# One-head attention in a graph network: VectorE adds the gathered rows to PSUM in place of TensorE's identity product and ScalarE's copy

**Profiler page.** One profiled execution on the slowest core, in us unless ns is written; L12 is line 12 of the kernel. 1 busy time (PEld: TensorE's weight loads), 2 busy tenths in 40 slices (PEclk: granted clock), 3 DMA queues, 4 the chain that ended last, 5 costly groups with the idle time before them and its releaser, 6 DMA issues. The chain is left out here.

```text
span 10155.6 us, 175588 instructions
## 1 busy us (share of the span) xinstructions
PE 7254.1 (71%) x39927; PEld 5986.6 (59%) x39928; DVE 6733.2 (66%) x14267; ACT 2567.9 (25%) x8516; POOL 6623.8 (65%) x6493
## 2 busy tenths in 40 slices
PE   4954444438888677775667888868888788778887
PEld 3954444437777555553445666656666666656666
DVE  6864445454444699997666887876666666676666
ACT  2620000011111100003663111134333343334433
POOL 0058888857777177774554766627777677757776
PEclk7976666655555799998998888879988999989998
DMA  4345555552222377775552333324444444434444
GB/s 134 73 87 96 94 96 96 95 121 82 81 81 79 73 245 247 246 247 164 174 173 76 95 93 95 94 71 156 152 154 149 138 156 153 154 123 161 156 150 148
DMA packets 773348, 1335.73 MB, mean 132 GB/s; under 512 B 159701, under 2 KB 498049, under 8 KB 732449
## 3 DMA queue, kind: packets, MB, share of 16 engines
q1 hardware_dynamic: 476080, 880.56, 26.4%
q0 software_dynamic: 297072, 453.23, 19.3%
HBM read 1063.69 MB, written 270.46 MB: 131 GB/s over the span
## 5 line engine op out<-in xcount | busy, mean ns | idle before, releaser
L2010 POOL DMA_INDIRECT T<-gather_d,srci x1260 | 1227.7, 974 | 674.3 <-issue 380.6
L907 POOL DMA_INDIRECT added_d<-T,slots x832 | 1301.4, 1564 | 283.5 <-issue 235.2
L2010 POOL DMA_INDIRECT LG<-gather_d,srci x1248 | 1224.6, 981 | 380.3 <-issue 378.8
L1213 POOL DMA_INDIRECT T<-wide_d,srci x832 | 853.1, 1025 | 462.7 <-issue 246.2
L975 DVE TENSOR_TENSOR T<-T,PS 128x129 f32 (+1 forms) x2930 | 757.3, 285 | 503.9 <-PE PS L2066 480.2
L1000 POOL DMA_INDIRECT T<-gather_d,srci x832 | 799.0, 960 | 347.4 <-issue 253.3
L825 PE MATMUL PS<-T 128*128 128x128 f32 x1664 | 422.1, 434 | 787.7 <-DVE T L864 787.7
L2139 DVE TENSOR_TENSOR_SCAN T<-T,PS 128x512 f32<-128x512 f32 x624 | 796.2, 1276 | 143.9 <-issue 100.6
L825 PEld LDWEIGHTS PS<-T 128*128 128x128 f32 x1664 | 361.3, 320 | 844.4 <-DVE T L864 844.4
L1620 POOL DMA_INDIRECT T<-gather_d,srci x624 | 622.1, 997 | 353.7 <-issue 182.9
L2053 PE MATMUL PS<-T 128*128 128x128 f32 x5016 | 763.7, 300 | 91.2 <-DVE T L2146 90.9
(11 more groups left out here) (326 smaller groups left out, 16327.1 us busy)
## 6 DMA issues: line engine op xcount, KB each, us to landing
T<-quads_d SPq DMA_DIRECT2D x315, 1024.0 KB
T<-edge_rows_d SPq DMA_DIRECT2D x210, 512.0 KB
edge_rows_d<-T SPq DMA_DIRECT2D x208, 512.0 KB, 2.8
onehot_t_d<-T SPq DMA_DIRECT2D x208, 256.0 KB, 3.4
T<-onehot_t_d SPq DMA_DIRECT2D x208, 256.0 KB
H<-onehot_t_d SPq DMA_DIRECT2D x208, 256.0 KB
T<-gather_d,srci POOLq DMA_INDIRECT x2716, 2.5
T<-in_ea SPq DMA_DIRECT2D x832, 36.0 KB
```

Of the source, the lines that this page charges most:

```text
L907: gp.indirect_dma_start(added_d[u][:, :], bass.IndirectOffsetOnAxis(ap=slots[:, k:k + 1], axis=0), part(OUT[r], u), None, compute_op=ALU.a ...
L1213: gp.indirect_dma_start(part(R[n % deep], u, width), None, table[:, :], bass.IndirectOffsetOnAxis(ap=srci[:, k:k + 1], axis=0)).then_inc(r ...
L2010: gp.indirect_dma_start(part(R[n % DEEP], u), None, gather_d[:, :], bass.IndirectOffsetOnAxis(ap=srci[:, k:k + 1], axis=0)).then_inc(rows_ ...
```

**Timings so far.**

| what | value |
|---|---|
| median of 3 runs | 10164.51 us |
| the profiled execution | 10157.51 us |
| its span | 10155.6 us |
| TensorE matmul busy | 7254.1 us (71%) |
| VectorE busy | 6733.2 us (66%) |
| ScalarE busy | 2567.9 us (25%) |
| GpSimd busy | 6623.8 us (65%) |
| DMA, mean rate | 132 GB/s |

**Reference program.**

```python
xl = (x @ Wl + bl).reshape(n, heads, c)
xr = (x @ Wr + br).reshape(n, heads, c)
ee = (e_attr @ We).reshape(-1, heads, c)
m = xl[src] + xr[dst] + ee
m = jnp.where(m > 0, m, NEG * m)                # NEG = 0.2
alpha = _seg_softmax(jnp.einsum('ehc,hc->eh', m, att), dst, n)
out = jax.ops.segment_sum(alpha[:, :, None] * xl[src], dst, num_segments=n)
```

**Patch.** The third product leaves TensorE's sum, and ScalarE's copy is left out. VectorE waits for the bank and for the four gathered tiles, and adds the two with one `tensor_tensor` from PSUM and SBUF into the buffer `M`. It then signals `laid`, which frees the bank. GpSimd's first refill of the buffers waits on `logits_made` instead of `products_made`.

```diff
@@ gpsimd
                         if BATCH <= n < HOLD:
-                            gp.wait_ge(products_made.h, products_made.done(n - BATCH))
+                            gp.wait_ge(logits_made.h, logits_made.done(n - BATCH))
@@ tensor, logits
                         for u in range(GROUP):
-                            T_.matmul(part(bank(r % 2), u), part(OT[r % RING], u), T2[:, bass.ds(bs[u] * DIM, DIM)], start=False, stop=False)
-                        for u in range(GROUP):
-                            pe.wait_ge(rows_in[r % DEEP][u].h, rows_in[r % DEEP][u].at(32 * j + (16 * (r // DEEP) + 16)))
-                            last = T_.matmul(part(bank(r % 2), u), ident[:, :], part(R[r], u, both)[:, 0:DIM], start=False, stop=u == GROUP - 1)
+                            last = T_.matmul(part(bank(r % 2), u), part(OT[r % RING], u), T2[:, bass.ds(bs[u] * DIM, DIM)], start=False, stop=u == GROUP - 1)
                         last.then_inc(products_made.h, 1)
@@ scalar, slot
-                        if not tail:
-                            act.wait_ge(products_made.h, products_made.done(n))
-                            act.wait_ge(logits_made.h, logits_made.done(n - 2))
-                            S_.activation(M[r % 2], bank(r % 2), ACT.Copy).then_inc(laid.h, 1)
@@ vector
-                    for s in (logits_made, hots_made, added):
+                    for s in (logits_made, laid, hots_made, added):
                         s.lead(dve)
-                    def reduce(n, r):
+                    def reduce(n, j, r):
                         m = M[r % 2]
-                        dve.wait_ge(laid.h, laid.done(n))
+                        dve.wait_ge(products_made.h, products_made.done(n))
+                        for u in range(GROUP):
+                            dve.wait_ge(rows_in[r % DEEP][u].h, rows_in[r % DEEP][u].at(32 * j + (16 * (r // DEEP) + 16)))
+                        c.link(V.tensor_tensor(split(m), split(bank(r % 2)), split(R[r], both)[:, :, 0:DIM], ALU.add))
+                        dve.sem_inc(laid.h, 1)
                         c.link(V.scalar_tensor_tensor(m, m, 0.2, m, ALU.mult, ALU.max))
```

More of the change, by code:

```diff
@@ L1723, in _ @@
                 def _(act):
-                    laid.lead(act)
                     def slot(j, r, first=False, tail=False):
-                        n = j * HOLD + r
-                        if not tail:
-                            act.wait_ge(products_made.h, products_made.done(n))
-                            act.wait_ge(logits_made.h, logits_made.done(n - 2))
-                            S_.activation(M[r % 2], bank(r % 2), ACT.Copy).then_inc(laid.h, 1)
                         if r % BATCH == 4 and (not first or r > BATCH):
@@ L1829, in slot @@
                         if not tail:
-                            reduce(n, r)
+                            reduce(n, j, r)
                         m, mr = n - LAG, r - LAG
@@ L1843, in _ @@
                     with dve.Fori(1, trips) as j:
-                        c.open(j - 1, 120)
+                        c.open(j - 1, 120 + HOLD)
                         for r in range(HOLD):
```

**After the run.** Slower: a run takes 1.2% more time than it did.

The changed kernel takes 10293.07 us (median of 4 runs, 10290.68 to 10295.84) beside 10167.24 us of the kernel before (median of 4): 126 us more, a ratio of 1.0123 with a 95% interval of 1.0107 to 1.0139. The profiled execution after took 10295.09 us, its span 10293.1 us.

A forecast was written before the change was run, and what follows sets the result against it. The prediction took VectorE's own chain to set most of the stage's time: 10164.5 us, plus 166 for the add with its waits and signal, minus 73 of old waits, gives 10258; it predicted 10255 us, 8 in 10 between 10222 and 10305.

The forecast's parts named there:

- VectorE's chain sets the stage: In the changed stage, VectorE's own work, links and issue take 932 of 1000 us, 5.36 us per group.
- The relief gives back at most 81 us, most of it taken: Dropping the identity product and ScalarE's copy returns at most VectorE's waits for the copy, 0.39 us per group; 73 us counted.
- The add costs 0.80 us per group, with its waits and signal.: VectorE's new 128x512 add, with four more waits and a signal, lengthens its chain by 166 us in all.
- The sum: Whole kernel: 10164.5 + 166 - 73 = 10258 us, or 6.2 us per group; 10255 us was predicted.
- the tenth of the old waits that was to stay: A tenth of VectorE's old waits in the stage was left in the forecast as not given back.
- TensorE no longer holds VectorE even if its clock falls: In the changed stage TensorE, a quarter lighter, should not hold VectorE even at a lower granted clock.
- GpSimd stays below the new period: GpSimd's gathers and their issue need at least 5.1 us per group, below the new period of 6.2 us.
- The idle time at the loop's turn stays: VectorE's idle "issue" time at each turn of the stage's loop should stay as before.
- The other way that was weighed: Part of VectorE's issue idle really waits for TensorE's slower slots; ends about 10140 us; faster by over 0.2%: chance 0.06.

**Why the prediction was right in its direction, and which term it sized wrong.**

The main cause: VectorE's in-order chain already set the pace of the attention stage, and the change put onto it, for each of 208 groups, a 0.69 us add and about 0.34 us of waiting and signalling instructions around it, while the work taken from TensorE and ScalarE could give back only VectorE's old waits for ScalarE's copy, 0.39 us per group. The kernel went from 10167.24 to 10293.07 us, a ratio of 1.0123 [1.0107, 1.0139].

- **VectorE's chain sets the stage** (predicted: 93% of its time is its own). This held. In the changed kernel VectorE waits for no other engine in 1000 us of the stage. With TensorE's identity product taken out of the old kernel and nothing put onto VectorE, the kernel gained 41 us and not the 268 us that the product's 1.29 us per group would be (224.6 us of its rows in 174 groups; the prediction said about 1 us). With that product put back into the changed kernel, the time rose by 12 us, which is not clear of the noise.
- **The relief gives back at most 81 us, most of it taken** (predicted 73 us). All 67.9 us of waits per 1000 us vanished; over the whole stage VectorE's waits for other engines fell from 104.3 to 18.4 us, by 86 us. But half of them would have vanished without the relief: with the add put alone into the old kernel, TensorE and ScalarE working as before, the wait fell to 32.8 us per 1000. A longer chain hides waits by itself. What the relief earned is 41 us (the product out of the old kernel) to 48 us (the add alone in the old kernel, 10270.36 us, beside the changed kernel with the add raising the signal itself and TensorE waiting for the gathered tiles, 10221.93 us).
- **The add costs 0.80 us per group, with its waits and signal.** This is the term that was mis-sized. The instruction was right: 0.691 us measured, from a row of 0.695. The allowance of some 0.08 us for four more waits and a signal was not. The trace after has 0.26 us of idle time ahead of the add and 0.15 us behind it, of which 0.07 us stood there before (11.8 us for 174 groups): 0.691 + 0.26 + 0.15 - 0.07 = 1.03 us per group. Two runs show what these are. With the signal raised by the add itself and no instruction of its own, the gap behind the add fell from 0.15 to 0.03 us and the kernel took 10262.47 us, 31 us less. With the four waits for gathered tiles moved to TensorE, the gap ahead of the add fell from 0.26 to 0.08 us and it took 10243.26 us, 50 us less. With both it took 10221.93 us, 71 us less.
- **The sum.** With 1.03 in place of 0.80, 208 x 1.03 - 81 = 133 us, where the medians show 126 us and the traces 131; the prediction's sum was 166 - 73 = 93 us. Per group: 5.36 + 1.03 = 6.39 us, and the window holds 156 to 157 groups in 1000 us, 6.4 us each. The forecast of 10255 us was 38 us low, inside its range of 10222 to 10305 us but in its upper part. By luck two smaller misses cancel: the tenth of the old waits that was to stay, 8 us, went as well, and the loop's turn took 7 us more.
- **TensorE no longer holds VectorE even if its clock falls.** It did fall, from 0.87 to 0.61, and the product with the node table's block went from 323 to 394 ns; still VectorE waited for it nowhere in the 1000 us of the window. At the start of the stage it did, 14.0 us in 11 waits.
- **GpSimd stays below the new period.** It did: in its larger group of gathers the time it waits for TensorE's sums rose from 65.7 to 149.9 us in 1000.
- **The idle time at the loop's turn stays.** This missed by about 7 us: it grew from 3.5 to 4.1 us a turn, 0.04 us per group. It was back at 3.5 us in three kernels: with the four waits moved (35.4 us at ten turns), with the signal raised by the add (33.9 us, 3.4 each), and with TensorE's product put back and VectorE's instructions untouched (31.2 us at nine turns). So the count of VectorE's instructions does not set it, and why it grew is open. It holds some 7 us of each of the savings of 31, 50 and 71 us.
- **The other way that was weighed, that idle time laid to issue is a wait for TensorE.** This did not hold: with the identity product taken out of the old kernel, the issue time at eleven turns was 38.7 us, where it was 38.8.

The price of the add itself agrees with the Trainium skill, "VectorE: DVE Perf Modes", section "The TRN2 errata — SBUF-src ops pay a fixed extra latency per instruction": by its formula for an fp32 `tensor_tensor`, (N + 151) / 0.96 ns, the estimate for 512 columns is 691 ns, which is what the rows show here for a PSUM and an SBUF input. The table in that section has a higher fixed term for PSUM sources than for SBUF ones, 120 cycles beside 58; no such difference shows here, where the add took 691 ns from PSUM and 687 to 702 ns when both inputs were in SBUF.

**What to carry to other kernels.**

Before moving work to an engine, add up what it does without waiting for anyone: at 80% busy VectorE had 7% to give, and most of the idle rest was its own links and issue. Count the synchronization of the moved work at the price of that engine's queue. Put waits for data that has long arrived on an engine with slack that must be waited for anyway, and let the instruction raise the signal itself: with the same arithmetic this was worth 71 of the 126 us that the change had cost, some 8 of them at the loop's turn for a reason that is open.

**What the runs showed of the hardware.**

- A wait that is already satisfied costs time in an in-order chain. VectorE's four waits for gathered tiles left two records per group, of 50 ns each and 0.10 us from start to start. Moving them away took 0.18 us per group out of the gap ahead of the add, and the kernel took 50 us less.
- A signal instruction of its own between a chained VectorE instruction and the next made a gap of 0.15 us, although it takes 21 ns; without it the gap was 0.03 us. The Trainium skill, "VectorE: DVE Perf Modes", section "The DRAIN you can't avoid", says of eight copies with a semaphore after each, beside eight with one after the last alone, that "the semaphore costs nothing extra here". The 0.03 us gap of a plain link agrees with it as far as it goes, since no run here leaves the semaphore out.
- Less TensorE work hardly made TensorE less busy. With the identity product out of the old kernel, matmuls in 1000 us fell from 4709 to 3415, the granted clock from 0.87 to 0.69, and busy time went from 851.60 to 859.14 us (4.9 to 4.8 us per group).
